# Far rows x[src] carried in the sorted edge records of a four-layer graph kernel

**Profile.** The page is one execution under the profiler, slowest core; times in us unless marked ns, Lnnn a source line. Parts: engine busy times, 40 slices in busy tenths (PEclk is TensorE's granted clock), DMA queues, the critical chain, the costliest instruction groups (busy, mean ns, idle before and its releaser), DMA issues. The chain is left out here.

```text
span 5457.5 us, 78065 instructions
## 1 busy us (share of the span) xinstructions
PE 3933.3 (72%) x17022; PEld 2757.3 (51%) x17022; DVE 3752.6 (69%) x13507; ACT 2850.4 (52%) x7699; POOL 3638.6 (67%) x3584
## 2 busy tenths in 40 slices
PE   3999767777749998867877455555555554888886
PEld 2777325555525555536665455555555553444443
DVE  3888796766647877755554577777777774677776
ACT  2999315545526666645554344444444443555554
POOL 3740007777767777767777677777777775677775
PEclk9999899999978988877677555555555555898888
DMA  5666201111137776653332333333333332122221
GB/s 66 215 213 213 91 4 40 36 40 36 39 77 195 203 197 185 179 129 78 91 90 81 65 75 76 76 75 76 76 75 74 76 76 47 42 49 49 48 46 33
DMA packets 901557, 495.52 MB, mean 91 GB/s; under 512 B 587234, under 2 KB 793185, under 8 KB 901288
## 3 DMA queue, kind: packets, MB, share of 16 engines
q1 hardware_dynamic: 747616, 269.53, 20.5%
q0 software_dynamic: 128576, 222.93, 14.3%
q10 hardware_dynamic: 25116, 0.60, 0.3%
HBM read 271.92 MB, written 251.30 MB: 96 GB/s over the span
## 5 line engine op out<-in xcount | busy, mean ns | idle before, releaser
L1089 POOL DMA_INDIRECT x<-l_out,l_to x784 | 797.9, 1018 | 289.8 <-issue 229.6
L1083 POOL DMA_INDIRECT l_xs<-x,l_of x588 | 611.4, 1040 | 281.1 <-issue 170.1
L818 POOL DMA_INDIRECT rec_c<-sort_out_d,sort_at x392 | 406.8, 1038 | 304.7 <-DVEq L1002 185.6
L1799 PE MATMUL l_ps_cols<-l_pick,l_over 128*128 128x4 f32 x784 | 180.8, 301 | 540.8 <-DVE l_y L1968 538.6
L1799 PEld LDWEIGHTS l_ps_cols<-l_pick,l_over 128*128 128x128 f32 x784 | 220.5, 341 | 556.7 <-issue 498.2
L1083 POOL DMA_INDIRECT l_xd<-x,l_of x392 | 417.5, 1065 | 119.5 <-issue 118.5
L1083 POOL DMA_INDIRECT l_other<-row,l_of x392 | 396.5, 1011 | 129.8 <-issue 118.7
L1083 POOL DMA_INDIRECT l_own<-row,l_of x392 | 391.0, 997 | 119.5 <-issue 119.2
L1819 PE MATMUL l_ps_step<-l_differ,l_spread_score 128*128 128x128 f32 x784 | 295.7, 481 | 124.1 <-ACT l_spread_score L1843 124.1
L888 ACT ACTIVATE sort_running<-sort_run 128x391 f32<-128x391 f32 x390 | 172.6, 495 | 374.4 <-PE sort_run L852 374.4
L928 DVE TENSOR_SCALAR sort_oh_quot<-sort_iota_q,sort_quot 128x391 bf16<-128x391 f16 x784 | 297.6, 407 | 0.1
(11 more groups left out here) (393 smaller groups left out, 13268.8 us busy)
## 6 DMA issues: line engine op xcount, KB each, us to landing
row<-iso_row SPq DMA_DIRECT2D x98, 544.0 KB
l_f_row<-row SPq DMA_DIRECT2D x48, 1024.0 KB
x<-l_f_y SPq DMA_DIRECT2D x96, 512.0 KB, 4.3
iso_x_in<-x SPq DMA_DIRECT2D x98, 256.0 KB
x<-iso_x SPq DMA_DIRECT2D x98, 256.0 KB, 2.0
sort_key_row<-keys SPq DMA_DIRECT2D x98, 256.0 KB
x_slot<-l_out SPq DMA_DIRECT2D x49, 256.0 KB, 3.0
x<-l_out,l_to POOLq DMA_INDIRECT x784, 2.3
```

What stands on the lines that cost most here:

```text
L818: pool.indirect_dma_start(table, bass.IndirectOffsetOnAxis(ap=at[:, c.slot, i, t:t + 1], axis=0), out_d[:, c.slot, t, lo:hi], None, bounds ...
L1083: pool.indirect_dma_start(out[:, c.slot, t, :], None, table, bass.IndirectOffsetOnAxis(ap=self.of[:, c.slot, which, t:t + 1], axis=0), bou ...
L1089: pool.indirect_dma_start(table, bass.IndirectOffsetOnAxis(ap=self.to[:, c.slot, t:t + 1], axis=0), rows[:, c.slot, t, :], None, bounds_ch ...
L1799: mm(over_rows[:, t, :], over[:, k, ts], pick[:, :], start=True, stop=True)
```

**Timings so far.**

- device time, median of 3: 5448.77 us (5442.99 to 5457.43)
- the profiled execution, its own time: 5459.21 us
- its span in the trace: 5457.5 us
- busy PE / DVE / ACT / POOL: 3933.3 / 3752.6 / 2850.4 / 3638.6 us
- granted TensorE clock, mean: 0.763 of full speed
- bytes moved by DMA: 495.52 MB

**Computes.**

```python
h = relu(edge_length_embedded @ W_fc1 / sqrt(10))
w = h @ W_fc2 / sqrt(100);  wA, wB, wC, wD = four parts of 32 columns of w
si0, si1 = lin_irreps(x0, x1, W_si_0e, W_si_1o)
y0, y1 = lin_irreps(x0, x1, W_l1_0e, W_l1_1o)
g0 = y0[edge_src]; g1 = y1[edge_src]
outA = wA * g0 * sh0; outB = wB * g0 * sh1; outC = wC * g1 * sh0; outD = wD * einsum(g1, sh1) / sqrt(3)
mid0 = [segment_sum(outA, dst), segment_sum(outD, dst)] / 4
mid1 = [segment_sum(outB, dst), segment_sum(outC, dst)] / 4
o0, o1 = lin_irreps(mid0, mid1, W_l2_0e, W_l2_1o)
out = [si0 + 0.5 * o0, si1 + 0.5 * o1]
...
x = layernorm(x + L0(x, src, dst, edge_attr_4, edge_attr_10))
x = layernorm(x + L1(x, src, dst))                      # mean of neighbours, matmul, relu
x = layernorm(x + L2(x, [src, dst]))                    # attention over edges both ways
x = layernorm(x + L3(x, node_vec, src, dst, edge_type_64, edge_weight))
```

**Modification.** The rows x[src] are no longer gathered in `l0`. GpSimd gathers them in edge order during `iso` (196 indirect DMAs of 128 rows), SyncE stores them to a new table `xs_edge`, and in the second pass of `sort` SyncE loads 512 of them for each group beside the attributes, into words 20 to 147 of the record. The record grows from 80 to 592 bytes; it is scattered by the same number of DMAs. `l0` loads whole records and transposes x[src] out of them; `l1` and `l3` load the first 20 words of each. Half of the node_vec gathers stay in `iso`; the other half move to the first pass of `sort`.

```diff
+REC_X = REC + D
...
@@ build_isolated, SyncE
+                    if e is not None and e.slot % 2 == 0:
+                        at, s = e.i * (CH // 2), e.slot // 2
+                        sp.wait_ge(xs_fetched[s], e.landed(16 * TPC))
+                        rows_e = T.xs_edge[at:at + CH] if isinstance(at, int) else T.xs_edge[bass.ds(at, CH)]
+                        sp.dma_start(rows_e.rearrange("(p t) c -> p t c", t=TPC), xs[:, s]).then_inc(xs_stored[s], 16)
...
-                run_chunks(sp, n, R, [T0, X1 + 2, W3 + 2], step)
+                run_chunks(sp, n, R, [T0, X1 + 2, W3 + 2, 2], step)
@@ build_isolated, GpSimd
-                for j in range(g.TT):
-                    pool.indirect_dma_start(T.nv[:, j:j + 1], None, node_vec, ...)
+                for e in range(groups):
+                    s = e % GR
+                    if e >= GR:
+                        pool.wait_ge(xs_stored[s], 16 * (e // GR))
+                        hold(pool, w)
+                    for t in range(TPC):
+                        pool.indirect_dma_start(xs[:, s, t, :], None, T.x,
+                                                bass.IndirectOffsetOnAxis(ap=T.ends[:, 1, e * TPC + t:e * TPC + t + 1], axis=0),
+                                                bounds_check=bound, oob_is_err=False).then_inc(xs_fetched[s], 16)
+                    for j in range(e * 2, e * 2 + 2):
+                        fetch_node_vec(nc, pool, T, j, node_vec, bound, nv_fetched)
@@ build_sort
-        out_d = P.sb("out_d", [LE, 2, GT, REC], I32)
+        out_d = P.sb("out_d", [LE, 2, GT, REC_X], I32)
...
+                    sp.dma_start(out_d[:, c.slot, :, REC:REC_X],
+                                 edges(T.xs_edge).rearrange("(p t) c -> p t c", t=GT).bitcast(I32))\
+                      .then_inc(attrs_landed[c.slot], 16)
...
+                for j in range(2 * (TT // GT), TT):
+                    fetch_node_vec(nc, pool, T, j, node_vec, bound, nv_fetched)
...
-                                                                    (T.rec_d, 0, REC, bound_d),
+                                                                    (T.rec_d, 0, REC_X, bound_d),
...
+                dve.wait_ge(nv_fetched, 16 * (TT - 2 * (TT // GT)))
+                v.tensor_copy(words[:, :, W_NV], T.nv[:, :].bitcast(I32))
...
-                    dve.wait_ge(attrs_landed[gr.slot], gr.landed(32))
+                    dve.wait_ge(attrs_landed[gr.slot], gr.landed(48))
@@ build_layer0
-        S = Slots(P, nc, g, w, T.rec_d, REC, n, False)
+        S = Slots(P, nc, g, w, T.rec_d, REC_X, n, False)
-        xs = P.sb("xs", [128, R, TPC, D])
-                        S.gather(pool, c, 0, xs, T.x, bound, gathered)
-                        pe.wait_ge(gathered[turn.slot], turn.landed(128))
+                        pe.wait_ge(gathered[turn.slot], turn.landed(64))
-                        transpose4(nc, ps_w[1], xs[:, turn.slot], w["ident"])
+                        transpose4(nc, ps_w[1], S.rec[:, turn.slot, :, REC:REC_X].bitcast(F32), w["ident"])
@@ build_layer1, build_layer3
-        S = Slots(P, nc, g, w, T.rec_d, REC, n, False)
+        S = Slots(P, nc, g, w, T.rec_d[:, 0:REC], REC, n, False)
@@ build_program
-    T.rec_d = table("rec_d", [g.ED + 2, REC], I32)
+    T.rec_d = table("rec_d", [g.ED + 2, REC_X], I32)
+    T.xs_edge = table("xs_edge", [g.ED, D])
```

More of the change, by code:

```diff
@@ L474, in build_isolated @@
         nv_fetched = P.sem("nv_fetched")
+        GR = R // 2
+        xs = P.sb("xs", [128, GR, TPC, D])
+        xs_fetched, xs_stored = P.sems("xs_fetched", GR), P.sems("xs_stored", GR)
+        groups = g.TT // TPC
         def rows(table, c):
@@ L487, in step @@
                 def step(cs):
-                    t0, x1c, w2 = cs
+                    t0, x1c, w2, e = cs
+                    if e is not None and e.slot % 2 == 0:
[3 more added lines that the diff above has]
+                        sp.dma_start(rows_e.rearrange("(p t) c -> p t c", t=TPC), xs[:, s]).then_inc(xs_stored[s], 16)
                     if t0 is not None:
@@ L504, in step @@
                         store(w2, "row2", T.row2, row2[:, w2.slot], ac_["row"])
-                run_chunks(sp, n, R, [T0, X1 + 2, W3 + 2], step)
+                run_chunks(sp, n, R, [T0, X1 + 2, W3 + 2, 2], step)
+                for s in range(GR):
+                    sp.wait_ge(xs_stored[s], 16 * turns(groups, s, GR))
                 for name in ("x1", "row2"):
@@ L513, in _ @@
                 node_vec = A["node_vec"].rearrange("(n a) -> n a", a=1)
-                for j in range(g.TT):
[L516 to L519, removed]
+                for e in range(groups):
[9 more added lines that the diff above has]
+                        fetch_node_vec(nc, pool, T, j, node_vec, bound, nv_fetched)
+                pool.wait_ge(nv_fetched, 16 * 2 * groups)
             @block.tensor
@@ L647, in build_isolated, with fetch_node_vec @@
         end_phase(nc, P)
+def fetch_node_vec(nc, pool, T, j, node_vec, bound, fetched):
+    pool.indirect_dma_start(T.nv[:, j:j + 1], None, node_vec,
+                            bass.IndirectOffsetOnAxis(ap=T.ends[:, 0, j:j + 1], axis=0),
+                            bounds_check=bound, oob_is_err=False).then_inc(fetched, 16)
 def project(nc, out, xT, w):
@@ L719, in build_sort @@
         at = P.sb("at", [LE, 2, 3, GT], I32)
-        out_d = P.sb("out_d", [LE, 2, GT, REC], I32)
-        pad = P.sb("pad", [1, REC], I32)
+        out_d = P.sb("out_d", [LE, 2, GT, REC_X], I32)
+        pad = P.sb("pad", [1, REC_X], I32)
         ps_look = [[P.ps(f"look{k}{s}") for s in range(2)] for k in range(3)]
@@ L730, in build_sort @@
         keys_landed, attrs_landed, scattered = (P.sems(s, 2) for s in ("keys_landed", "attrs_landed", "scattered"))
-        padded = P.sem("padded")
+        padded, nv_fetched = P.sem("padded"), P.sem("nv_fetched")
         def cols(tab, c, size=1):
@@ L747, in _ @@
                 n_pads = 0
-                for table, width, slots in ((T.rec_c, 2, g.EC), (T.rec_d, REC, g.ED)):
+                for table, width, slots in ((T.rec_c, 2, g.EC), (T.rec_d, REC_X, g.ED)):
                     for row in (0, slots + 1):
@@ L807, in _ @@
                 nc.gpsimd.memset(zeros[:, 0:1], 0.0).then_inc(made, 1)
-                bound_c, bound_d = pool.to_reg(g.EC + 1), pool.to_reg(g.ED + 1)
+                bound_c, bound_d, bound = pool.to_reg(g.EC + 1), pool.to_reg(g.ED + 1), pool.to_reg(N - 1)
+                node_vec = A["node_vec"].rearrange("(n a) -> n a", a=1)
+                for j in range(2 * (TT // GT), TT):
+                    fetch_node_vec(nc, pool, T, j, node_vec, bound, nv_fetched)
                 def step(cs):
@@ L919, in _ @@
                 for i, tab in ((W_DST, T.ends[:, 0, :]), (W_SRC, T.ends[:, 1, :]), (W_SRC + 1, T.ends[:, 0, :]),
-                               (W_TYPE, T.kind[:, :]), (W_NV, T.nv[:, :].bitcast(I32)), (W_EW, T.ew[:, :].bitcast(I32))):
+                               (W_TYPE, T.kind[:, :]), (W_EW, T.ew[:, :].bitcast(I32))):
                     v.tensor_copy(words[:, :, i], tab)
```

**Outcome.** About level: a run takes 0.35% less time than it did.

| | before | after |
|---|---|---|
| device time, median of 10 runs each | 5451.97 us | 5432.49 us |
| lowest to highest | 5441.96 to 5457.96 | 5415.11 to 5445.37 |
| the profiled execution, its own time | 5459.21 us | 5417.30 us |
| bytes moved by DMA | 495.52 MB | 546.87 MB |

The ratio after to before is 0.9965, with a 95% interval of 0.9949 to 0.9981: 19 us faster, where 49 were predicted. Both profiled executions lie at an edge of their kernel's runs, so their difference of 41.9 us isn't the effect of the change. (In the 40 slices shown for the kernel before, the line DMA is the busy share of the DMA engines in tenths, not GB/s; and layer 0 starts at 1595 us, in slice 12, and ends in slice 18.)

What follows compares the result with a forecast made beforehand. GpSimd's indirect DMAs were taken to pace layer 0 from about 1900 us on, with TensorE the limit after the change. 5448.8 - 58 (layer 0) + 10 (isolated stage 7, sort 3) gave about 5400 us, range 5360 to 5438.

Steps and rivals of the forecast that it cites:

- the mechanism and the new pace: Layer 0: without four of twelve DMAs GpSimd needs about 11 us a chunk, and TensorE becomes the limit at 14.9 us.
- GpSimd's 272 us: Layer 0: GpSimd time of the 196 indirect DMAs taken out, said to be worth only about 58 us.
- 31 of the 49 chunks ran at GpSimd's pace; each saves 1.7 us: 53 us: Layer 0, from about 1900 us on: chunks paced by GpSimd at 16.7 us drop to 14.9 us, saving 53 us.
- some 5 us more: Layer 0's start and end: first chunk ready four gathers earlier and last scatters less late, a further gain of some 5 us.
- with the longer loads and clears I allow 3 us: Sort: GpSimd's scatter count stays and wider rows cost it nothing, so only 3 us are added, longer loads and clears included.
- 7 us for the isolated stage: Isolated stage: 26 MB more lift the DMA share from 0.63 to about 0.78, for which 7 us were allowed.

**Why the gain was 19 us and not 49.**

**The main cause.** Taking the four gathers of x[src] out of each chunk of layer 0 shortens that layer by 39.6 us (31 to 40 over all the traces), where 58 were predicted. GpSimd no longer sets the pace there and TensorE does, but it had set it for only 19 of the 48 steps. The work put in their place costs 22 us ahead of layer 0, where 10 were predicted: 16.6 in the sort and 5.8 in the isolated stage. The difference is 17.2 us in the traces, 19 in the medians. Each side was run by itself: layer 0 without these gathers and nothing in their place was 29 us faster than the kernel before (19 to 39), and all the additions with layer 0 as before were 21 us slower (13 to 30).

**Right: the mechanism and the new pace.** The prediction said that TensorE, freed of GpSimd, would do a chunk in 14.9 us, as in the early part of layer 0 in which GpSimd still had a lead, and that most of GpSimd's 272 us would therefore be worth nothing. It is 14.95 us in the mean over the layer, and 15.2 in its first 24 steps, the same in both kernels; TensorE is busy 97% of each stretch. With the narrow records and no gathers of x[src] the 48 steps took 717.8 us, and 717.8 to 721.5 in three traces of the changed layer, so no cost of the 592-byte records shows there. With two of three weight matmuls left out, 1.8 us of TensorE a chunk, the 48 steps took 676.8 us and the early ones 1.7 us less each: TensorE is the limit, though not alone for long.

**Wrong: "31 of the 49 chunks ran at GpSimd's pace; each saves 1.7 us: 53 us".** It measured 34.5 us (31 in two other traces of the changed layer). The price of a chunk was right and their number wrong, by more than a third. From 1900 us on, all chunks were counted as slow. But up to 2020 us the kernel before keeps the pace of the changed one, 15.2 us a chunk: GpSimd's lead lasted eight chunks longer than was counted. The next 19 chunks, up to 2346 us, lose 1.75 us each, 33.3 us together, nearly the whole gain. The last five take 59.9 us before and 59.5 after and lose nothing either, though GpSimd issues gathers until 2376 us; why they don't is open. The stretch of 1900 to 2100 us, which the prediction did not read, shows the first half of this: 666 matmuls for 718 and 643 in its neighbours.

**Partly right: "some 5 us more" for an earlier first chunk and less late scatters.** The first scan comes 53.1 us after the first index for 58.4 before, 5.3 us earlier (3.7 in the two other traces). At the end nothing came: from the last scan to layer 1's first spread matmul it takes 42.3 us before and 42.5 after.

**Wrong: "with the longer loads and clears I allow 3 us" for the sort.** It measured 16.6 us. The prediction looked at the second pass, where GpSimd's count of scatters sets the pace: there the wide records cost 2.0 us, as it thought. It put at nothing, without a word, the 98 gathers of node_vec that the change moves into the counting pass. They fit in its length, GpSimd was idle there, and they still cost 13.1 us (166.9 us for 153.7 from the first to the last matmul), because VectorE is busy all of that pass and each of these DMAs makes one pair of its compares 0.14 us late. Without these gathers the pass took 153.8 us again.

**Right in size for a wrong reason: 7 us for the isolated stage.** It measured 5.8 us, 4 to 6 over all the traces, so that the size fits is luck. The DMA traffic that was blamed, 0.78 of the engines for 0.63, costs nothing there: with the store of the gathered rows four steps later in SyncE's order and the same traffic the stage took 530.7 us, for 536.0 in the changed kernel and 530.2 before. The cost was a wait at the start: SyncE held x's loads back until GpSimd's first rows had landed.

**Open.** The profiled execution is also 24 us shorter in layers 1 to 3, which the change hardly touches. In five variants that part took 2985.6 to 2998.8 us, and the 2985.6 belong to one that is there the kernel before, whose own trace has 3009.0, so this isn't laid to the change. Layer 0 itself varies by up to 5.5 us between traces of the same code, and the kernel before has one full trace only, so the two sides of the sum are known to a few us each.

**What to carry to other kernels.**

When one engine's queue stops being the limit, what is gained is the number of steps that ran at its pace times the difference of the two paces. That number is read step by step over the whole stage, its start and its end too: here 19 of 31 steps taken for slow were slow. Work moved to where an engine is idle is free only if it doesn't touch the engine that sets the pace there: 98 DMA issues of an idle GpSimd beside a fully busy VectorE cost 13 us. A new wait in an in-order queue goes behind the loads that the stage starts with: ahead of them it cost 4 to 6 us here.

**What the runs showed of the hardware that was not expected.**

An indirect DMA that GpSimd issues held VectorE up by 13.1 us / 98 = 0.13 us, while VectorE ran compares from 16-bit inputs into bf16: in each DMA period of 1.32 us two of three pairs of compares took 0.39 and 0.40 us from start to start, and one took 0.53. The issue itself shows 1.0 us, so VectorE was held for a small part of it only. The Trainium skill, "SBUF — State Buffer", section "SBUF: two separate sides", has a port pair that VectorE, in its two-port modes, and GpSimd share as an exclusive lock, where the later one blocks fully. That the two contend agrees with this trace, 0.14 us a time; whether it was this port no run here shows.

In the same pass TensorE's granted clock stood at 0.83 and 0.79 in the mean while GpSimd issued and VectorE did 457 instead of 510 instructions in 100 us. It was at 1.00 after the last gather of the same pass, and all along with the gathers left out. It cost nothing, as TensorE waited for VectorE.

Scattering rows of 592 bytes instead of 80 left the median issue at 987 ns for 982. The pass took 805.7 to 808.5 us in five traces with the wide rows and 805.3 and 805.9 in two with the narrow ones.
